# Cross attention: row sums moved from ScalarE's exponentials to a VectorE reduction, and one VectorE copy moved ahead of the reciprocal

### What does this kernel compute?

```python
x = x + xattn(layernorm(x), ctx, ctx, mask)

def xattn(Q, K, V, mask):            # 16 heads, HD = 16, 77 keys
    q, k, v = heads(Q @ Wq.T + bq), heads(K @ Wk.T + bk), heads(V @ Wv.T + bv)
    scores = einsum('bhqd,bhkd->bhqk', q, k) / sqrt(HD)
    scores = where(mask == 0, -1e9, scores)
    probs = softmax(scores, axis=-1)
    z = einsum('bhqk,bhkd->bhqd', probs, v)
    return merge(z) @ Wo.T + bo
```

### Which lines change?

The exponentials no longer accumulate their row sums. VectorE adds the exponentials of a unit, four rows of 77, in one `tensor_reduce` with its own semaphore `sum1_ready`. The reciprocal waits for that and moves behind the copy of unit `u-2`, in the steps that have such a copy.

```diff
+        sum1_ready = signal("sum1_ready", len(CROSS))
...
                     for g in range(groups):
                         e = E[:, u % ER, g * width:(g + 1) * width]
-                        if total is None:
-                            last = f(e, e, ACT.Exp, bias=mx[:, u % ER, g:g + 1], scale=sign)
-                        else:
-                            last = f(e, e, ACT.Exp, bias=mx[:, u % ER, g:g + 1], accum_out=total[:, u % ER, g:g + 1])
+                        last = f(e, e, ACT.Exp, bias=mx[:, u % ER, g:g + 1], scale=sign)
                     last.then_inc(probs, 1)
...
-                        exponentials(u, u, 4, C, e1_ready, p1_ready, sums)
+                        exponentials(u, u, 4, C, e1_ready, p1_ready)
...
                     if 1 <= u <= len(CROSS):
                         dve.wait_ge(p1_ready, due(p1_ready, it, u - 1))
-                        v.reciprocal(rsums[:, (u - 1) % ER, :], sums[:, (u - 1) % ER, :]).then_inc(rs1_ready, 1)
+                        v.tensor_reduce(sums[:, (u - 1) % ER, :], E[:, (u - 1) % ER, 0:4 * C].rearrange("p (g n) -> p g n", g=4), AX_X, ALU.add).then_inc(sum1_ready, 1)
                     if u >= 3 and u % 2 == 1:
                         w = u - 2
                         dve.wait_ge(full_of(("t1", w)), full_at(("t1", w), it))
                         v.tensor_copy(PT[0:C, w % PR, :], bank_of(("t1", w))[0:C, :]).then_inc(pt1_odd, 1)
+                    if 1 <= u <= len(CROSS):
+                        dve.wait_ge(sum1_ready, due(sum1_ready, it, u - 1))
+                        v.reciprocal(rsums[:, (u - 1) % ER, :], sums[:, (u - 1) % ER, :]).then_inc(rs1_ready, 1)
```

More of the change, by code:

```diff
@@ L846, in features, with exponentials @@
                     ins.then_inc(feat_a, 1)
-                def exponentials(u, n, groups, width, scores, probs, total=None, sign=1.0):
+                def exponentials(u, n, groups, width, scores, probs, sign=1.0):
                     act.wait_ge(scores, due(scores, it, n))
```

### Where does the old version spend its time?

One profiled execution on the slowest core, in us unless ns is written; L12 is line 12 of the kernel. 1 busy time (PEld: TensorE's weight loads), 2 busy tenths in 40 slices (PEclk: granted clock), 3 DMA queues, 4 the chain that ended last, 5 costly groups with the idle time before them and its releaser, 6 DMA issues.

```text
span 7108.9 us, 120267 instructions
## 1 busy us (share of the span) xinstructions
PE 6362.3 (89%) x38430; PEld 4932.2 (69%) x38430; DVE 4155.8 (58%) x11007; ACT 3235.8 (46%) x8480; POOL 2252.5 (32%) x2723
## 2 busy tenths in 40 slices
PE   6699898998989899898998989899898998989899
PEld 3477676776867677676776767677676776767677
DVE  4465566556565565566556565555566556555555
ACT  1244445344453544445354453544445354444544
POOL 0124243143422324243142423324243142423324
PEclk7799999999999999999999999999999999999999
DMA  3001010010100101010010200101010010200101
GB/s 112 7 7 44 7 33 25 7 50 1 48 10 19 38 7 44 7 36 22 7 50 1 49 8 22 35 7 44 7 38 19 7 50 1 50 7 23 34 7 46
DMA packets 313140, 184.46 MB, mean 26 GB/s; under 512 B 15252, under 2 KB 310164, under 8 KB 312468
## 3 DMA queue, kind: packets, MB, share of 16 engines
q1 hardware_dynamic: 312468, 176.08, 9.6%
HBM read 165.52 MB, written 10.52 MB: 25 GB/s over the span
## 4 chain that ended last, share of the span: by engine, by line
PE 45%; issue 35%; DVE 11%; POOL 6%; ACT 3%; POOLq 0%; DVEq 0%; ACTq 0%; SPq 0%; DMA 0%
PE bank L740 12%; PE bank L470 5%; PE bank L481 4%; PE bank L705 4%; POOL e_cols L1541 2%; PE bank L751 2%; PE bank L673 2%; PE bank L769 2%; DVE h_cols L1303 2%; PE bank L645 2%; PE bank L592 2%; PE bank L624 2%; DVE ss L1290 1%; DVE o_cols L1312 1%; PE bank L744 1%
## 5 line engine op out<-in xcount | busy, mean ns | idle before, releaser
L740 PEld LDWEIGHTS bank<-qk_cols,o_cols 128*128 128x128 f32 x8192 | 955.5, 191 | 163.8 <-issue 162.1
L740 PE MATMUL bank<-qk_cols,o_cols 128*128 128x129 f32 x8192 | 1041.7, 280 | 6.6 <-DVE mx L1452 6.5
L854 ACT ACTIVATE e_cols<-e_cols,mx 128x256 f32<-128x256 f32 (+1 forms) x2048 | 860.4, 478 | 241.0 <-DVE mx L1217 227.8
L1576 POOL TENSOR_TENSOR o_cols<-h_cols 128x256 f32<-128x256 f32 x1024 | 622.9, 630 | 734.5 <-DVE h_cols L1403 638.0
L1532 POOL TENSOR_TENSOR rstd<-rstd,half 128x2 f32<-128x2 f32 x160 | 112.2, 701 | 2314.0 <-DVE rstd L1169 2314.0
L1556 POOL TENSOR_TENSOR h_cols<-h_cols,rotl 128x256 f32<-128x256 f32 x512 | 545.8, 1086 | 800.5 <-DVE h_cols L1303 800.5
L1442 DVE TENSOR_TENSOR e_cols<-bank,third 128x512 f32<-128x512 f32 x512 | 353.9, 691 | 627.2 <-ACT third L965 625.8
L470 PE MATMUL bank<-w_qkv,F 128*128 128x512 f32 x1536 | 685.4, 596 | 37.3 <-DVE h_cols L1303 26.3
L862 ACT COPY e_cols<-bank 128x512 f32<-128x512 f32 (+1 forms) x1024 | 593.7, 580 | 133.4 <-PE bank L631 106.9
L481 PE MATMUL bank<-F,w_w 128*128 128x256 f32 x2816 | 621.0, 379 | 23.3 <-DVE F L1202 23.3
L481 PEld LDWEIGHTS bank<-F,w_w 128*128 128x128 f32 x2816 | 527.1, 189 | 102.6 <-ACT F L845 30.0
(11 more groups left out here) (235 smaller groups left out, 12026.9 us busy)
## 6 DMA issues: line engine op xcount, KB each, us to landing
qk_cols<-tap_rows SPq DMA_DIRECT2D x512, 260.0 KB, 3.4
xin<-in_x SPq DMA_DIRECT2D x17, 512.0 KB, 3.5
out<-y SPq DMA_DIRECT2D x16, 512.0 KB
w_qkv<-in_L_ffn_wqkv SPq DMA_DIRECT2D x2, 1536.0 KB, 9.9
w_w<-in_w1p SPq DMA_DIRECT2D x2, 1408.0 KB, 13.7
ctxT<-in_ctxT SPq DMA_DIRECT2D x16, 154.0 KB, 3.4
tap_rows<-F SPq DMA_DIRECT2D x4, 514.0 KB, 8.4
w_w<-in_w2p SPq DMA_DIRECT2D x2, 768.0 KB, 11.7
```

Source lines behind the costliest of these rows:

```text
L740: last = mm(b[:, lo:lo + P + 1], S4[:, (u + 1) % DR, n, jt, :], band[:, (u + 1) % BR, n, jt:jt + P + 1][:, ::-1], start=j == 0 and jt == 0 ...
L854: last = f(e, e, ACT.Exp, bias=mx[:, u % ER, g:g + 1], scale=sign)
L1576: g.tensor_tensor(S4[:, u % DR, n], after, middle, op)
```

### How fast was the old version?

| what | value |
|---|---|
| median of three runs | 7104.59 us |
| profiled execution, its own time | 7110.73 us |
| its span | 7108.9 us |
| TensorE matmul, busy | 6362.3 us (89%) |
| VectorE, busy | 4155.8 us (58%) |
| ScalarE, busy | 3235.8 us (46%) |
| GpSimd, busy | 2252.5 us (32%) |
| exponentials of cross attention (line 856), 1024 recorded | 354.5 us, mean 350 ns |

### What was predicted before the run?

ScalarE and a ring of waits through VectorE were taken to bound the kernel at once. Pair growth of 0.7 to 1.05 us made 80 to 130 us, ScalarE saving some 5; taken as 100, forecast 7205 us, range 7160 to 7240.

### Faster or slower?

Run time went up by 1.9%.

The changed kernel takes 7238.02 us (median of four, 7227.9 to 7247.25) against 7104.43 us before: a ratio of 1.0186, 95% interval 1.0169 to 1.0204, or 133.6 us more. The profiled execution took 7247.25 us, its span is 7245.5 us.

A forecast was written before the change was run, and what follows sets the result against it.

The forecast's parts named there:

- the ring: Cross attention: reciprocal to transposes, odd transposes, odd copy, next even reciprocal become a closed loop of waits, 4.3 us a pair.
- 4.3 us a pair, 3.95 if TensorE's link shrinks to 1.5: Pair of units: links 1.10 + 1.85 + 0.67 + 0.69 us; 3.95 with 1.5 between the transposes.
- 0.7 to 1.05 us a pair, some 100 us in all, forecast 7205: Growth per pair, mostly exposed; seven to eight pairs in 16 steps make 80 to 130 us, taken as 100.
- ScalarE's shorter exponentials save some 5 us, at the start of a stage: ScalarE without accumulator reads: part of a microsecond saved only at the start of a stage, some 5 us in all.
- the rival case of 7040 us: ScalarE alone sets the pace; a pair loses 0.5 us, about 7040 us; faster by over 0.2% had chance 0.03.
- The added reductions cost 474 ns each: VectorE: 16 added reductions a step at the maximum's 474 ns, 7.6 us a step, 121 us over 16 steps.

The follow-up runs named there:

- the shorter link: Against the changed kernel, TensorE in odd steps does the scores of unit u+3 behind the transposes of unit u; 7185.37 us, ratio to before 1.0117.

### Why was the prediction right, and where its size was off?

The main cause is the order. With the reciprocal moved behind the copy, and the sums still accumulated by ScalarE, the kernel took 7181.96 us against 7104.47, 77.5 us more; with the sums moved to VectorE and the old order it took 7152.67 us, 48 us more; both together cost 133.6 us. So the order is the larger part and the moved sums the smaller. The 8 us left over are less than the 19 us between the changed kernel's fastest and slowest run. The profiled executions split as follows (means in us; the stage runs from a step's first GpSimd product of cross attention to the first GpSimd operation of the local attention):

| kernel | stage | rest of the step | granted clock, first 9 us of the stage |
|---|---|---|---|
| before | 43.9 | 381.8 | 0.87 |
| changed | 51.7 | 382.4 | 0.73 |
| order alone | 49.5 | 380.6 | 0.77 |
| sums on VectorE, old order | 47.0 | 381.4 | 0.86 |
| changed, one scores product moved out of the link | 49.3 | 380.7 | 0.82 |
| before, without sums and division | 42.3 | 381.0 | 1.00 |

In the stage itself the order adds 5.6 us a step, the sums 3.1, and both together 7.8, less than the sum of the two: the ring hides a part of the reductions.

- "Slower, by a ring of four links that closes when the reciprocal stands behind the copy": right. A regular pair of units went from 3.26 to 4.10 us. The even unit's reciprocal lets GpSimd and then the transposes go, the odd unit's transposes follow 1.78 us later, its copy 0.64 us after them, and the next even reciprocal 0.60 us after that. The order alone gives the same 4.11 us. Taking one scores product out of the 1.78 us link, with no work removed, gave 3.83 us a pair and took 53 us off the time.
- "4.3 us a pair, 3.95 if TensorE's link shrinks to 1.5": the regular pair is 4.10. The link did not shrink to the distance of the two reciprocals, since TensorE has its own work in it; the sum counted the copy whole, 0.69 us, where the next operation starts after 0.60.
- "0.7 to 1.05 us a pair, some 100 us in all, forecast 7205": the size was off. Measured 7238.02 us, inside the range of 7160 to 7240 but at its upper edge. The stage of cross attention grew by 7.8 us a step, 125 us, where the sum had some 6.3. The mis-sized term is the growth of a pair, taken as one figure for all. Three of the seven intervals between the even units of a step grew by more than 1.05 us. The first grew by 1.37 (2.74 to 4.11 us), because the old kernel's first units ran ahead of any ring; the order alone makes it 3.94. The next grew by 1.7 on average (3.72 to 5.43): in 11 of the 16 steps it took about 6 us, and in the step looked at TensorE's clock was at half there and the link between the transposes took 3.25 us instead of 1.78. Units 10 to 12 grew by 3.0 (3.19 to 6.15), because the two output projections, 2 us together, stand in that link; three of the 16 steps took 7.5 us there and the others 5.8. The interval after it gave 1.0 back.
- "ScalarE's shorter exponentials save some 5 us, at the start of a stage": no run measures this by itself in the changed kernel. In the old kernel, with the sums and the division left out, the time fell by 31 us, mostly in the first units of each step and in part because the clock stayed at full there. A regular pair stayed at 3.26 us, so the rival case of 7040 us, with ScalarE alone setting the pace, did not hold even for the old kernel.
- "The added reductions cost 474 ns each": right, 466 ns. They hide in the ring of a regular pair (4.10 us with and without them), yet cost 56 us on top of the new order. One part lies where VectorE has other work: the interval of units 12 to 14, with the residual sum and the layer norm's moments, is 5.73 us with them and 4.72 without, 16 us over the 16 steps. Another part goes with the clock: it was low more often in the changed kernel, in the stage and behind it, as the next paragraphs show.

The clock's share can be seen in the changed kernel itself. Two of its steps, each with the same work (windows: length, busy time of each engine, granted clock):

```profile
4656.00:4691.00 35.00, 21.99 (x200) 14.89 (x204) 28.23 (x80) 19.64 (x68) 11.97 (x17) 0.94 0.01 1
5088.00:5127.00 39.00, 27.70 (x204) 18.34 (x204) 27.75 (x78) 19.49 (x66) 11.85 (x17) 0.78 0.00 1
```

From first to last GpSimd product the first took 33.1 us at a mean clock of 0.94, the second 37.4 us at 0.78; the mean of the 16 steps is 35.6. The kernel before had 28.1 us in its best steps and 28.6 on average. With the order alone the best steps took 31.8 us and the mean 33.2. By these differences, mean less best, about 2.5 us a step, 40 us, of the changed kernel is low clock, against 1.4 us a step, 22 us, with the order alone, and 0.5 us a step, 8 us, before; this is an estimate, since no run held the clock fixed. The Trainium skill, "TensorE: Matmul & The Clock Gate", Part 1, says that the gate is at half rate by default and that activity releases it. The trace agrees: the clock was at half from 1618 us, after TensorE had been busy for 0.38 us from 1614 to 1616 and 1.18 us from 1616 to 1618, and back at full by 1626, after 1.95, 1.29 and 2.00 us in the three stretches of 2 us from 1618 on.

Outside the stage the instructions are the same in all these kernels, and yet the rest of a step took 382.4 us in the changed kernel, 380.6 with the order alone, 380.7 with the shorter link and 381.8 before. Much of this is the clock again. One stretch of each local attention layer, between two table loads of ScalarE, has two lengths, about 37.0 us and about 38.7 us. Both forms in the changed kernel:

```profile
859.60:896.60 37.00, 35.45 (x169) 30.31 (x169) 12.01 (x33) 6.99 (x12) 0.70 (x1) 1.00 0.00 1
1293.30:1332.00 38.70, 37.16 (x169) 31.51 (x169) 12.01 (x33) 7.00 (x12) 0.70 (x1) 0.96 0.00 1
```

Every short one, in every kernel, had a granted clock of 1.00 and every long one 0.96. Of the 32 in a program the changed kernel had 15 long ones, the kernel before 11, and the order alone and the shorter link 4 each. The 11 that the changed kernel has more than the order alone make 18 us, of the 28 us by which the rest of its 16 steps is longer.

What stays open: the other 10 of these 28 us, and why the clock falls in some steps and not in others with the same instructions.

### What carries over to other kernels?

Before an operation is moved on an engine, write down who waits for it and what the operation that it is put behind waits for: here a reciprocal of 0.17 us moved behind a copy joined two units' chains into one ring, and cost 77.5 us though VectorE had idle time. Shorten such a ring by taking work out of its links, even where no engine gets less to do: moving a scores product out of one link took 53 us off. And price a ring in each part of the stage: at its start, where the clock is low, and where a long operation stands in a link.

### What did the runs show of the hardware?

- Four exponentials of 128x77 run in 1.11 us without accumulated sums (a row of the changed kernel is below), starting 0.25 us apart; with them they start 0.34 us apart, as in the first units of a step before, where each read of 0.19 us overlaps its neighbours. So the four accumulated sums of a unit cost ScalarE some 0.37 us, while the one reduction that replaces them costs VectorE 0.47 us: the work is not smaller at its new place. The Trainium skill, "ScalarE: Activation LUTs", section "What ACT_TABLE_LOAD costs", puts an ACTIVATE with a bias in memory at about 280 ns + 0.833 ns per element, back to back ones overlapping by about 93 ns; for 77 elements that is an estimate of 344 ns and 251 ns apart, and the trace agrees (mean 348 ns, 0.25 us apart).

```profile
1637.74 1.11 ACT L854 ACTIVATE e_cols<-e_cols,mx 128x77 f32<-128x77 f32 x4 [1.10 <-DVE mx L1215]
```

- A `tensor_reduce` over 308 fp32 elements took 466 to 474 ns, the `tensor_tensor` of the same size 464 to 468 ns. The Trainium skill, "VectorE: DVE Perf Modes", section "The perf-mode tier table", lists both at the 1x rate for fp32, and the trace agrees: their times lie within 10 ns of each other.
- The half clock lengthens the ring's TensorE link, from 1.78 to 3.25 us. The changed kernel's steps took 33.1 to 37.4 us from first to last product with the same instructions, at mean clocks of 0.94 and 0.78. A stretch of the local attention took 37.0 us at a granted clock of 1.00 and 38.7 at 0.96, again with the same instructions. The granted clock in the first 9 us of the stage was 0.87 before, 0.73 in the changed kernel and 1.00 without the sums; that the waits of the ring are what brings it down was not tried, since no run held the clock fixed.
